# Finish of a transformer block with 64 experts: shared results added into eight PSUM banks before the last results land, and result rows of four chunks loaded in whole transfers

**Trace summary.** One profiled execution on the slowest core, in us unless ns is written; L12 is line 12 of the kernel. 1 busy time (PEld: TensorE's weight loads), 2 busy tenths in 40 slices (PEclk: granted clock), 3 DMA queues, 4 the chain that ended last, 5 costly groups with the idle time before them and its releaser, 6 DMA issues. The chain is left out here.

```text
span 1116.2 us, 16422 instructions
## 1 busy us (share of the span) xinstructions
PE 892.7 (80%) x5114; PEld 286.6 (26%) x5190; DVE 818.9 (73%) x1314; ACT 685.8 (61%) x1416; POOL 557.9 (50%) x729
## 2 busy tenths in 40 slices
PE   6648999999999999999999999999986542636166
PEld 3311222222222222222222222222211321524133
DVE  5798888889889989988988998898841441313048
ACT  5715777777787777778778777777875210324113
POOL 6780020223356455645735555574566665366635
PEclk9868999999999999999999999999998666677679
DMA  5893522012332222222223212000223001420197
GB/s 139 255 263 62 131 65 63 14 38 58 78 105 87 91 91 56 56 50 82 82 91 102 51 39 50 6 6 15 80 80 93 2 3 44 138 72 17 60 388 249
DMA packets 114254, 96.35 MB, mean 86 GB/s; under 512 B 51567, under 2 KB 86673, under 8 KB 113399
## 3 DMA queue, kind: packets, MB, share of 16 engines
q1 hardware_dynamic: 96918, 88.12, 27.1%
q0 software_dynamic: 14336, 4.25, 1.8%
q10 hardware_dynamic: 2912, 2.93, 1.2%
HBM read 49.36 MB, written 65.24 MB: 103 GB/s over the span
## 5 line engine op out<-in xcount | busy, mean ns | idle before, releaser
L297 DVE TENSOR_REDUCE half_max<-s_pair 128x2 f32<-128x1024 f32 x512 | 602.1, 1218 | 75.0 <-PE s_pair L286 70.4
L1451 ACT ACTIVATE probs<-st_bank 128x512 f32<-128x512 f32 x1024 | 544.0, 603 | 168.3 <-PE st_bank L1547 155.5
L1313 POOL DMA_INDIRECT table<-rows,keys_i x256 | 255.6, 998 | 182.1 <-PE pv_bank L1556 67.6
L1547 PE MATMUL st_bank<-q_stack,k_stack 98*128 98x512 bf16 (+1 forms) x948 | 304.2, 388 | 18.0 <-ACT probs L1451 9.7
L1556 PE MATMUL pv_bank<-probs,values 128*9 128x512 f32 x2048 | 268.7, 597 | 8.0 <-ACT unit_out L1386 3.0
L286 PE MATMUL s_pair<-k_stack,q_stack 64*128 64x512 bf16 x1024 | 202.9, 395 | 30.5 <-DVE half_max L297 25.4
L286 PEld LDWEIGHTS s_pair<-k_stack,q_stack 64*128 64x128 bf16 x1024 | 49.2, 93 | 346.7 <-issue 200.5
L1547 PEld LDWEIGHTS st_bank<-q_stack,k_stack 98*128 98x128 bf16 (+1 forms) x1024 | 77.7, 97 | 169.6 <-issue 87.1
L1762 POOL DMA_INDIRECT results<-out,ids x64 | 62.3, 973 | 54.6 <-ACT out L1824 38.2
L1795 DVE TENSOR_TENSOR h<-s_pair,gsig 128x256 f32<-128x256 f32 x16 | 6.8, 425 | 71.2 <-ACT gsig L1816 64.6
L1202 POOL CAST shift<-minus_max 128x16 bf16<-128x16 f32 x32 | 6.5, 202 | 98.0 <-DVE minus_max L303 97.9
(11 more groups left out here) (257 smaller groups left out, 869.8 us busy)
## 6 DMA issues: line engine op xcount, KB each, us to landing
results<-zeros SPq DMA_DIRECT2D x8, 2048.0 KB
table<-blank SPq DMA_DIRECT2D x8, 772.0 KB, 7.1
probs<-table SPq DMA_DIRECT2D x16, 386.0 KB
q_stack<-q_image SPq DMA_DIRECT2D x96, 64.0 KB
k_stack<-k_image SPq DMA_DIRECT2D x96, 64.0 KB
k_image<-k_piece SPq DMA_DIRECT2D x16, 256.0 KB, 3.3
table<-rows,keys_i POOLq DMA_INDIRECT x256
q_image<-q_piece SPq DMA_DIRECT2D x8, 384.0 KB, 3.2
```

The source lines that it names most:

```text
L297: nc.vector.tensor_reduce(halves[:, h:HG:SIDE_HEADS, tile, half], stacks.s_pair[slot % S_SLOTS][:].rearrange("p (s k) -> p s k", s=SIDES), ...
L1313: pool.indirect_dma_start(out=table, out_offset=bass.IndirectOffsetOnAxis(ap=keys_i[c % 2][:, pick:pick + 1], axis=0), in_=rows[c % 2][:, ...
L1451: A.activation(probs[:, s % P_SLOTS, :], st_bank[at % ST_BANKS][:], ACT.Exp).then_inc(bank_free, 1)
L1547: M(bank(at)[:], k_stack[g][own, tile // PER, h, tile % PER * P:(tile % PER + 1) * P], q_stack[g][own, half, h, :], start=True, stop=True) ...
```

**Old kernel.**

| what | us |
|---|---|
| median of 3 runs | 1117.9 |
| the profiled execution: its time, its span | 1117.99, 1116.2 |
| PE, DVE, ACT, POOL busy in the span | 892.7, 818.9, 685.8, 557.9 |
| last round's indirect writes issued until | 1059.2 |
| finish begins | 1069.24 |
| VectorE on a whole piece, mean of one: L1950, L1952, L1955, L1967 | 1.22, 0.69, 0.69, 0.66 |
| the same: four L1958, four L1962 | 0.87, 0.38 |
| TensorE on a whole piece, later ones: two L1938, eight L1941 | 0.86, 3.43 |

**Computes.**

```python
x = x + layernorm(attention(layernorm(x)))     # 16 heads, relative bias
x = x + layernorm(ffn(layernorm(x)))

# ffn: 64 experts, the 8 best of each token, at most 128 tokens an expert
h  = silu(einsum('ech,efh->ecf', xe, w1)) * einsum('ech,efh->ecf', xe, w3)
ye = einsum('ecf,ehf->ech', h, w2)
out = segment_sum(vals * flat_w[:, None], flat_t, num_segments=T)   # 8 rows a token
shared = silu(x @ shared_gate.T) * (x @ shared_up.T) @ shared_down.T
return out + shared
```

**Patch.** All eight PSUM banks of the experts' stage (`turned_bank`, `up_bank`, `psY`) are kept as the sums of the finish. At the end of TensorE's program in the experts' block the shared results of pieces 0 to 4 are written into them (after the last reader of each bank), and those of pieces 5 to 7 after the last indirect write has landed; only pieces 8 and 9 get theirs in the finish. Pieces 0 to 4 are loaded in halves as before. Pieces 5 to 9 (the last four chunks) are loaded whole: all eight rows of a token by one transfer, into tiles in which high and low lie together; the four K stacks are one tensor now and hold two of these chunks, two new tiles the other two.

```diff
@@ -134,6 +134,10 @@
 HIGH_EARLY, LOW_EARLY = 4, 3
+AT_ONCE = 5
+SHARED_EARLY = 5
 assert TOPK - LOW >= Q
@@ -155,20 +159,35 @@
         self.weights_in = sem("weights_in")
-        q, k = stacks.q, stacks.k
-        self.high = [whole(a) for a in (q[0], q[1], q[2], q[3], k[0], k[2], k[3], k[1])]
+        self.high = [whole(a) for a in stacks.q]
         self.low = [flat[:, c * PER * LOW * DIM:(c + 1) * PER * LOW * DIM] for c in range(CHUNKS // 2)]
+        self.both = [stacks.k_all[:, g:g + 2].rearrange("p g c h i -> p (g c h i)").bitcast(F32) for g in range(0, GROUPS, 2)]
         self.results_in = [sem(f"results_in{c}") for c in range(len(PIECES))]
-    def place(self, parts, c):
-        first, tiles = PIECES[c].start % PER, PIECES[c].stop - PIECES[c].start
-        return parts[PIECES[c].start // PER].rearrange("p (t k d) -> p t k d", t=PER, k=LOW)[:, first:first + tiles]
-    def load_results(self, sp, results, c, half):
-        sp.dma_start(self.place((self.low, self.high)[half], c).rearrange("p t k d -> p t (k d)"),
+    def place(self, c, half):
+        chunk, first, tiles = PIECES[c].start // PER, PIECES[c].start % PER, PIECES[c].stop - PIECES[c].start
+        if c < AT_ONCE:
+            rows = (self.low, self.high)[half][chunk].rearrange("p (t k d) -> p t k d", t=PER, k=LOW)
+        else:
+            rows = self.both[chunk - CHUNKS // 2].rearrange("p (t v k d) -> p t v k d", t=PER, v=2, k=LOW)[:, :, half]
+        return rows[:, first:first + tiles]
+    def load_half(self, sp, results, c, half):
+        sp.dma_start(self.place(c, half).rearrange("p t k d -> p t (k d)"),
                      results.rearrange("(p t v k) d -> p t v (k d)", p=P, t=TILES, v=2)[:, PIECES[c], half, :]).then_inc(self.results_in[c], 16)
+    def load_both(self, sp, results, c):
+        chunk, width = PIECES[c].start // PER, TOPK * DIM
+        first, last = PIECES[c].start, PIECES[c].stop
+        sp.dma_start(self.both[chunk - CHUNKS // 2][:, (first - chunk * PER) * width:(last - chunk * PER) * width],
+                     results.rearrange("(p r) d -> p (r d)", p=P)[:, first * width:last * width]).then_inc(self.results_in[c], 16)
+    def loaded(self, engine, c):
+        engine.wait_ge(self.results_in[c], 32 if c < AT_ONCE else 16)
     def load_rows(self, sp, table, r):
         sp.dma_start(self.xe[r % DEEP], table[r * Q * CAP:(r + 1) * Q * CAP, :].rearrange("(k p) d -> p k d", p=P)).then_inc(self.xe_in[r % DEEP], 16)
@@ -196,7 +215,9 @@
         sb = lambda name, shape, dt=F32: ctx.enter_context(nc.sbuf_tensor(name, shape, dt))
         sem = lambda name: ctx.enter_context(nc.semaphore(name))
         self.q = [sb(f"q_stack{g}", [P, 2, HG, CHUNK], BF16) for g in range(GROUPS)]
-        self.k = [sb(f"k_stack{g}", [P, 2, HG, CHUNK], BF16) for g in range(GROUPS)]
+        self.k_all = sb("k_stacks", [P, GROUPS, 2, HG, CHUNK], BF16)
+        self.k = [self.k_all[:, g] for g in range(GROUPS)]
         self.probs = sb("probs", [P, P_SLOTS, CHUNK])
         self.values = sb("values", [P, GROUPS, TILES_T, HG * VW])
         self.loaded = [sem(f"loaded{g}") for g in range(GROUPS)]
@@ -1695,7 +1716,8 @@
             shared_down(7)
-def run_experts(nc, table, consts, rows_of, results):
+def run_experts(held, nc, table, consts, rows_of, results):
@@ -1719,7 +1741,9 @@
         behind, behind_count = sb("behind", [P, Q, E]), sb("behind_count", [P, Q])
         psX, psH = rows_of.turned_bank, rows_of.up_bank
-        psY = [two(ps, f"psY{a}_") for a in range(2)]
+        psY = [[held.enter_context(nc.psum_tensor(f"psY{a}_{odd}", [P, CHUNK], F32)) for odd in range(2)] for a in range(2)]
+        sums = [bank[:] for bank in psY[0] + psY[1]]
+        sums = psX + psH + sums
         slot_read = sem("slot_read")
         turned, xeT_ready, up_ready = sem("turnedD"), sem("xeT_ready"), sem("up_ready")
@@ -1745,12 +1769,12 @@
                 put_of(sp, r)
             sp.wait_ge(up_ready, ROUNDS - 1)
             for c in range(HIGH_EARLY):
-                rows_of.load_results(sp, results, c, 1)
+                rows_of.load_half(sp, results, c, 1)
             put_of(sp, ROUNDS - 1)
             sp.wait_ge(turned, ROUNDS)
             sp.wait_ge(slot_read, 2 * ROUNDS)
             for c in range(LOW_EARLY):
-                rows_of.load_results(sp, results, c, 0)
+                rows_of.load_half(sp, results, c, 0)
         @block.gpsimd
         def _(pool):
@@ -1885,8 +1909,23 @@
                 if r + 3 < ROUNDS:
                     turn(r + 3)
-def finish(nc, consts, rows_of, results, out):
+            def add_shared(c):
+                M(sums[c][:, 0:(PIECES[c].stop - PIECES[c].start) * DIM], ident[:],
+                  consts["shared"][:, PIECES[c], :].rearrange("p t d -> p (t d)"), start=True, stop=False)
+            pe.wait_ge(xeT_ready, ROUNDS)
+            pe.wait_ge(h_ready, ROUNDS)
+            pe.wait_ge(out_ready, Q * ROUNDS)
+            for c in range(SHARED_EARLY):
+                add_shared(c)
+            put_of(pe, ROUNDS - 1)
+            for c in range(SHARED_EARLY, len(sums)):
+                add_shared(c)
+    return sums
+def finish(nc, consts, rows_of, sums, results, out):
@@ -1897,15 +1936,15 @@
         pieces = PIECES
         size = lambda c: pieces[c].stop - pieces[c].start
         tiles = lambda c: pieces[c]
-        rows_of.low += [sb(f"low_rows{c}", [P, PER * LOW * DIM])[:] for c in range(CHUNKS // 2, CHUNKS)]
-        low, high = ([rows_of.place(parts, c) for c in range(len(pieces))] for parts in (rows_of.low, rows_of.high))
-        loaded = rows_of.results_in
+        rows_of.both += [sb(f"both_rows{c}", [P, PER * TOPK * DIM])[:] for c in range(CHUNKS - 2, CHUNKS)]
+        low, high = ([rows_of.place(c, half) for c in range(len(pieces))] for half in range(2))
         whole = consts["xfT"][:].rearrange("p (t d) -> p t d", t=TILES)
         stats, mv = sb("statsE", [P, TILES, 6]), sb("mvE", [P, TILES, 2])
         veps, rstd, less = sb("vepsE", [P, TILES]), sb("rstdE", [P, TILES]), sb("lessE", [P, TILES])
         minus_half = sb("minus_halfE", [P, PER])
-        bank = [ctx.enter_context(nc.psum_tensor(f"sum_bank{a}", [P, CHUNK], F32)) for a in range(2)]
+        sum_of = lambda c: sums[c % len(sums)][:, 0:size(c) * DIM].rearrange("p (t d) -> p t d", t=size(c))
         stored = sem("storedE")
         bank_done, summed = sem("bank_done"), sem("summed")
@@ -1919,10 +1958,12 @@
         @block.sync
         def _(sp):
-            for c in range(LOW_EARLY, len(pieces)):
+            for c in range(LOW_EARLY, AT_ONCE):
                 if c >= HIGH_EARLY:
-                    rows_of.load_results(sp, results, c, 1)
-                rows_of.load_results(sp, results, c, 0)
+                    rows_of.load_half(sp, results, c, 1)
+                rows_of.load_half(sp, results, c, 0)
+            for c in range(AT_ONCE, len(pieces)):
+                rows_of.load_both(sp, results, c)
             for c in range(len(pieces)):
                 sp.wait_ge(res_done, c + 1)
                 sp.dma_start(out[tiles(c).start * P:tiles(c).stop * P, :].rearrange("(t p) d -> p t d", p=P), whole[:, tiles(c), :]).then_inc(stored, 16)
@@ -1932,13 +1973,12 @@
         def _(pe):
             M = nc.tensor.matmul
             for c in range(len(pieces)):
-                if c >= 2:
-                    pe.wait_ge(summed, sum_step(c - 2, WHOLE))
-                to = bank[c % 2][:, 0:size(c) * DIM].rearrange("p (t d) -> p t d", t=size(c))
-                M(to, ident[:], shared[:, tiles(c), :], start=True, stop=False)
-                pe.wait_ge(loaded[c], 32)
+                if c >= len(sums):
+                    pe.wait_ge(summed, sum_step(c - len(sums), WHOLE))
+                    M(sum_of(c), ident[:], shared[:, tiles(c), :], start=True, stop=False)
+                rows_of.loaded(pe, c)
                 for r in range(LOW):
-                    mm = M(to, ident[:], high[c][:, :, r, :], start=False, stop=(r == LOW - 1))
+                    mm = M(sum_of(c), ident[:], high[c][:, :, r, :], start=False, stop=(r == LOW - 1))
                 mm.then_inc(bank_done, 1)
         @block.vector
@@ -1946,13 +1986,13 @@
             V = nc.vector
             def sum_and_stats(c):
-                dve.wait_ge(loaded[c], 32)
+                rows_of.loaded(dve, c)
                 V.tensor_tensor(low[c][:, :, 0:2, :], low[c][:, :, 0:2, :], low[c][:, :, 2:4, :], ALU.add).then_inc(summed, 1)
                 dve.wait_ge(summed, sum_step(c, PAIRS))
                 V.tensor_tensor(whole[:, tiles(c), :], low[c][:, :, 0, :], low[c][:, :, 1, :], ALU.add).then_inc(summed, 1)
                 dve.wait_ge(summed, sum_step(c, FOUR))
                 dve.wait_ge(bank_done, c + 1)
-                V.tensor_tensor(whole[:, tiles(c), :], whole[:, tiles(c), :], bank[c % 2][:, 0:size(c) * DIM].rearrange("p (t d) -> p t d", t=size(c)), ALU.add).then_inc(summed, 1)
```

(5 more changed lines are left out.)

**Predicted.** In the last 47 us TensorE first sets the pace, then VectorE; two early waits give 2.5 to 4.3 us, some half a microsecond is given back: 1117.9 - 3.6 = 1114.3 us, range 1111.5 to 1117.8.

**Outcome.** The kernel needs nearly the same time, 0.32% less.

The changed kernel takes 1111.78 us (median of 20 runs, 1105.85 to 1115.3) beside 1115.73 us of the kernel before in as many runs; the ratio is 0.9968, 95% interval 0.9954 to 0.9982. Taken from the 1117.9 us of before that is 1114.3 us, a gain of 3.6 us (2.0 to 5.1).

The account below looks back on a forecast made before the run.

Parts of the forecast that it names:

- two waits of VectorE for TensorE: In the finish, VectorE waits 3.56 us for the first bank and 1.23 us for the third; removed shared matmuls pay only there.
- the case with the clock up: Clock rises before or within the finish's first piece: both waits together give 4.3 us.
- the case without: Clock does not rise early in the finish: both waits together give 2.5 us.
- the half microsecond that it expected to give back later: VectorE, 4 us earlier, would catch up with the eighth piece's landing, giving back some half a microsecond.
- The work behind the eighth bank: End of the finish: the tail after VectorE's last sums stays.
- The clock: Three additions behind the last landing probably raise TensorE's clock before or within the first piece, up to 1.7 us more.
- Removed work later on: Later pieces: shared matmuls, 0.86 us a piece, come off TensorE, which no longer sets the pace; VectorE needs 4.51 us.
- the landings: Loads of the finish: 2.1 MB pieces take 5.5 us at some 379 GB/s; the eighth lands about 1095.5 us.
- the longer runs of bytes: Whole loads in the finish: longer runs may quicken them a little; nothing counted for it.
- The way to the other side: Gaps between landings drop TensorE's clock, late pieces take 6.9 instead of 3.4 us, end about 1119 us; slower by over 0.5%: 0.04.

**Why the prediction held, and which of its steps did not.**

The changed kernel took 1111.78 us beside 1115.73 us (ratio 0.9968), and its last stage, the finish, was 3.2 us shorter in the profiled execution. The finish sums ten pieces of result rows: for each, TensorE sums half of the rows into a PSUM bank, VectorE sums the other half and then adds the bank. The main cause of the 3.2 us: the first pieces are summed sooner, because TensorE starts the finish at its upper clock and without shared matmuls, and the quicker landings of the whole loads keep VectorE from losing that lead later. With three matmuls put ahead of the finish only to raise the clock, their result discarded, the finish took 45.41 us instead of 46.96; with these and whole loads (all eight rows of a token by one transfer, for the sixth to tenth piece) 44.47; with the early banks as well (eight banks, into which the shared results are added before the finish) 43.78. The parts do not simply add: whole loads by themselves gave nothing (47.39 us), and early banks with the raised clock but loads in halves (45.39 us) gave no more than the raised clock alone.

- **Where the gain can come from.** The forecast was 1114.3 us, from two waits of VectorE for TensorE, 3.56 us at the first bank and 1.23 us at the third, since afterwards VectorE sets the pace. That held. The first wait fell to 0.92 us and the second went, 3.87 us together. The sum had 4.3 us for the case with the clock up and 2.5 us for the case without, but its own terms (1.19 us of shared matmuls, 1.7 us of clock, 1.23 us of the second wait) come to 4.1 and 2.4 us; 4.1 us less the half microsecond that it expected to give back later is the 3.6 us of the forecast. The first wait cannot go to nothing: eight matmuls take 1.7 us at full clock, VectorE's own two additions ahead of the bank 1.1 us. The work behind the eighth bank was expected to stay, and it did: 10.83 us before, 10.84 us now, from VectorE's addition of that bank to its last instruction.
- **The clock.** That the additions behind the last landing would raise it "probably" was right: the granted clock went from 0.50 to 1.00 between 1061.6 and 1066.6 us. With all additions ahead of the landing the clock was 0.50 in the first 3.2 us of the finish, the first wait 2.83 us and the finish 1.0 us longer. The Trainium skill (TensorE: Matmul & The Clock Gate, What's actually happening) gives the same two levels, 1.2 and 2.4 GHz, the lower after idling and the upper after sustained work; the trace agrees, with 3.41 us for eight matmuls at the lower and 1.73 us at the upper level.
- **Removed work later on.** The shared matmuls of the later pieces were expected to bring nothing, as VectorE needs 4.5 us a piece. They brought 0.16 us: the fourth and fifth bank came at TensorE's 4.29 us a piece, just above VectorE's own 4.21 us for these pieces.
- **The steps that failed: the landings.** The prediction counted "nothing" for the longer runs of bytes and put the landing of the eighth piece at about 1095.5 us, 26.3 us into the finish. With loads in halves it landed at 28.1 us; with whole loads at 26.4 us. So the estimate for the old transfers was 1.8 us too early, and the gain of the new ones was left out; the two errors cancelled, which was luck, and the forecast give-back of half a microsecond came out as 0.91 us, at two pieces instead of one. Read rightly, the loads limit the finish as soon as VectorE gains 1.6 us (it took the eighth bank at 33.4 us, and could have had it at 28.0 + 3.8 = 31.8 us), which is just the 1.57 us that the early banks brought with loads in halves; the whole transfers are worth another 1.6 us to the kernel with early banks (45.39 against 43.78 us). That limit could have been read in the trace of before: the second half of the eighth piece was issued at 1082.85 us and took 14.4 us to land, which is 1097.25 us, 28.0 us into the finish. The lines of it, issue, size with time to landing, and the addition of the bank:

```profile
1082.85 2.58 SPq L170 DMA_DIRECT2D low_rows<-results  x1
...
low_rows<-results SPq DMA_DIRECT2D x1, 1024.0 KB, 14.4
...
1102.68 0.69 DVE L1955 TENSOR_TENSOR const_xfT<-const_xfT,sum_bank 128x512 f32<-128x512 f32 x1
```

- **The way to the other side.** Gaps between landings were feared to drop TensorE's clock. TensorE does idle 1.2 us before each late piece, but the granted clock stays 1.00 throughout, and a piece takes 3.7 us.

In sum 3.87 - 0.91 + 0.16 = 3.12 of the 3.18 us by the traces, 3.6 us (2.0 to 5.1) by the runs, 3.6 us forecast.

**What to carry to other kernels.**

When an early wait on the path is shortened, look at once for the next limit behind it: here the arrival of data, which had 1.6 us of slack and no wait to show for it in the profile of before. Compute landings from issue and time to landing of each transfer, not from a mean rate. Where a stage starts with TensorE at its lower clock because it idled until all engines met, look for work to put just ahead of that meeting, in time that is idle anyway: here even discarded matmuls brought 1.55 us, and taking the shared matmuls out of the stage 0.69 us more once the loads were quick enough.

**What the runs showed of the hardware.**

- Loads from HBM whose bytes lie in one run of 16 KB a partition moved 419 GB/s, runs of 2 KB 387 GB/s, at about the same busy share of the DMA engines (1.02 and 1.04). A piece of 2.1 MB landed every 4.9 instead of 5.4 us, and 8 KB runs were nearly as good, 5.0 us. The records of single packets show where the time goes: one of 2 KB took 88 ns on average, one of 8 KB 316 ns, one of 16 KB 619 ns. By an estimate from these three, some 12 ns of a packet do not depend on its length, a seventh of the time of 2 KB. The Trainium skill (DMA: Bandwidth & Descriptors, Where 436 GB/s comes from) states about 358 GB/s as the HBM side's limit for a core in such transfers and 435 as the fabric's ceiling. The traffic here, on one core alone, passes the former with either shape and stays below the latter, so for this case the measurement decides: 358 does not bind.
- SyncE had issued the last load at 1073.07 us (the three `both_rows` transfers together took 1.92 us from 1071.15 us) instead of 1092.6 us, and its first store at 1077.26 instead of 1092.64 us. The early stores did not compete with the loads, as they moved behind them. The stores write rows of 512 B, and between 1061 and 1095 us the changed kernel has no packet between 512 B and 2 KB (as many under 2 KB as under 512 B), though four stores had been issued:

```profile
DMA packets 3771, 13.86 MB, mean 408 GB/s; under 512 B 180, under 2 KB 180, under 8 KB 3226
...
result<-const_xfT SPq DMA_DIRECT2D x2, 256.0 KB, 11.6
result<-const_xfT SPq DMA_DIRECT2D x2, 128.0 KB, 19.0
```

  The first store landed 20.7 us after its issue, at about 1098.0 us.
- The granted clock rose while the three additions ran and was still 1.00 when the finish began, 0.9 us after they ended. Left to the finish itself it rose at another time from one execution to the next: in the kernel before the window from 4.3 to 7.8 us after the start has 0.90, in the kernel with whole loads alone the window from 4 to 6 us has 0.51. The three matmuls ahead of the finish did not always leave much time to spare: with discarded matmuls and loads in halves the clock was still 0.54 on average from 1063.5 to 1066.6 us, and the finish began at 1066.69 us with 1.00.
